# Layer-2 attention scores from two fp32r parts, two heads in the two halves of the TensorE array

**Profile.** One profiled execution on the slowest core, in us unless ns is written; L12 is line 12 of the kernel. 1 busy time (PEld: TensorE's weight loads), 2 busy tenths in 40 slices (PEclk: granted clock), 3 DMA queues, 4 the chain that ended last, 5 costly groups with the idle time before them and its releaser, 6 DMA issues.

```text
span 416.0 us, 6138 instructions; the slowest of 8 cores (401.8 to 416.0 us)
## 1 busy us (share of the span) xinstructions
PE 347.8 (84%) x2228; PEld 236.3 (57%) x2228; DVE 242.1 (58%) x504; ACT 172.8 (42%) x322; POOL 121.2 (29%) x205
## 2 busy tenths in 40 slices
PE   0561793399979969999999899999989898989894
PEld 0550762277748655866757688776656444444353
DVE  1463450368365837265425877964889597979022
ACT  1421332064427442323344345634322566666751
POOL 3274043003170625142523276432445000000000
PEclk9975776558677785885988999999999999999996
DMA  8447894564878796520511733399100660000001
GB/s 160 74 84 119 111 100 112 144 115 81 138 154 170 127 192 128 118 37 3 137 40 42 179 108 103 140 173 282 31 0 0 122 124 2 2 2 0 2 2 52
DMA packets 103313, 38.57 MB, mean 93 GB/s; under 512 B 81269, under 2 KB 99066, under 8 KB 102898
## 3 DMA queue, kind: packets, MB, share of 16 engines
q1 hardware_dynamic: 100754, 33.94, 41.7%
q10 hardware_dynamic: 2304, 4.20, 3.3%
q0 software_dynamic: 224, 0.03, 0.1%
HBM read 28.99 MB, written 9.22 MB: 92 GB/s over the span
## 4 chain that ended last, share of the span: by engine, by line
PE 57%; DMA 16%; DVE 12%; ACT 6%; SPq 4%; issue 3%; POOL 2%; ACTq 0%; POOLq 0%
PE PS L1085 31%; DMA scr_qk<-piece 6%; PE PS L1155 4%; PE PS L1156 4%; DMA piece<-scr_qk 4%; DVE nmp L879 4%; DMA piece<-scr_own 3%; ACT piece L1065 3%; PE PS L1277 3%; PE PS L1240 3%; PE PS L1264 3%; PE PS L1136 2%; SPq L524 2%; DMA piece<-in_b_o 2%; DVE piece L713 2%
## 5 line engine op out<-in xcount | busy, mean ns | idle before, releaser
L1085 PE MATMUL PS<-xb,piece 128*128 128x512 f32 (+1 forms) x336 | 87.8, 412 | 2.0 <-DVE piece L851 1.0
L1085 PEld LDWEIGHTS PS<-xb,piece 128*128 128x128 f32 x336 | 63.9, 224 | 13.5 <-DVE piece L851 1.5
L879 DVE TENSOR_REDUCE nmp<-PS 128x1 f32<-128x512 f32 (+1 forms) x96 | 53.3, 595 | 19.9 <-PE PS L1243 18.6
L1065 ACT ACTIVATE piece<-PS 128x1024 f32<-128x1024 f32 (+3 forms) x64 | 41.9, 705 | 20.8 <-PE PS L1267 13.1
L1085 PE MATMUL PS<-piece,piece 128*128 128x512 f32 (+1 forms) x216 | 45.5, 352 | 0.0
L700 POOL TENSOR_TENSOR piece<-piece,piece 128x512 fp32r<-128x512 f32 x20 | 30.1, 1504 | 44.7 <-ACT piece L1031 44.7
L1136 PE MATMUL PS<-piece,piece 104*128 104x128 bf16 x128 | 16.8, 297 | 28.1 <-DMA piece<-scr_qk 14.7
L809 DVE TENSOR_REDUCE nm<-PS 128x4 f32<-128x512 f32 x32 | 20.0, 683 | 33.1 <-PE PS L1136 33.1
L1155 PE MATMUL PS<-piece,piece 104*128 104x128 bf16 x128 | 37.5, 293 | 0.0
L1085 PEld LDWEIGHTS PS<-piece,piece 128*128 128x128 f32 x216 | 33.8, 189 | 5.7
L977 ACT ACTIVATE piece<-PS 128x512 f32<-128x512 f32 x32 | 19.0, 597 | 41.0 <-PE PS L1156 40.9
(11 more groups left out here) (148 smaller groups left out, 561.1 us busy)
## 6 DMA issues: line engine op xcount, KB each, us to landing
scr_qk<-piece SPq DMA_DIRECT2D x8, 384.0 KB, 7.5
piece<-scr_qk SPq DMA_DIRECT2D x16, 192.0 KB, 4.0
piece<-in_w_gate SPq DMA_DIRECT2D x10, 256.0 KB, 4.3
piece<-in_w_up SPq DMA_DIRECT2D x10, 256.0 KB, 3.6
piece<-in_w_down SPq DMA_DIRECT2D x10, 256.0 KB, 4.4
piece<-scr_qk SPq DMA_DIRECT2D x16, 128.0 KB, 3.6
scr_c<-piece ACTq DMA_DIRECT2D x8, 256.0 KB, 3.3
piece<-scr_c SPq DMA_DIRECT2D x8, 256.0 KB, 3.7
```

The source lines that it names most:

```text
L879: V.tensor_reduce(nmp[:, hh, i, part:part + 1], PS[:, BANK[event], 0:a_width(i, part)], AX.X, ALU.max).then_inc(s["a_maxed"], 1)
L1065: A.activation(PT[n % 2][:, 2 * p:2 * p + 2, 0:w], PS[:, 2 * p:2 * p + 2, 0:w], ACT.Exp, scale=SCALE).then_inc(s["p_ready"], 1)
L1085: last = M.matmul(to, left(a, k), right(z, k), start=start and n == 0, stop=stop and n + 1 == len(passes))
```

**Timings so far.**

| what | value |
|---|---|
| time, median of 3 runs | 415.7 us (415.33 to 416.14) |
| profiled execution, its own time | 417.78 us |
| its span, slowest core | 416.0 us (cores 401.8 to 416.0) |
| TensorE busy | 347.8 us, 84% |
| VectorE busy | 242.1 us, 58% |
| ScalarE busy | 172.8 us, 42% |
| GpSimd busy | 121.2 us, 29% |
| chain that ended last | PE 57%, DMA 16%, DVE 12%, ACT 6% |

**Task.**

```python
# layer 2, H = 16 heads of dk = 16
xn = layernorm(x)
kqv = xn @ W_kqv + b_kqv
K, Q, V = split(kqv)                       # each to (B, H, T, 16)
scores = einsum('bhtd,bhsd->bhts', Q, K)
scores = where(causal, -inf, scores)
attn = softmax(scores / sqrt(dk))
out = einsum('bhts,bhsd->bhtd', attn, V) @ W_o + b_o
x = x + out + moe(xn)                      # 8 experts, top 2, and shared ones
```

**Modification.** Keys and queries are split into two fp32r parts (high and the rest) in place of three bf16 parts. A head's stack has three blocks of 16 rows (high by high, high by rest, rest by high) and the 7 added rows: 55. Two heads lie in one column range of the stack, one from partition 0, one from partition 64, and their score matmuls read these halves. The rest is written by VectorE in one operation from PSUM; ScalarE writes only the high part. The mask matmul contracts over 64 rows, so each diagonal tile takes two. A step N serves two heads. The stack's transfers are issued by GpSimd, 12 a group, straight from fp32 data in HBM, and the rows are no longer first converted to bf16 in HBM. The order of step A alternates the two heads of a pair.

```diff
-ROWS_1 = ROWS + MAXR + OWN
+HALF = P // 2
+ADDED = MAXR + OWN
+RUNS_Q, RUNS_K = ((0, 2), (2, 1)), ((0, 1), (1, 2))
+ROWS_1 = ADDED + 3 * DK
+PAIRS = G4 // 2
-A_UNITS = [(hh, i, part) for hh in range(G4) for i in range(OWN) for part in range(...)]
+A_UNITS = [(p, s, i, part) for p in range(PAIRS) for i in range(OWN) for part in range(...) for s in range(2)]
...
-        KS = [take([G4, T], BF16) for _ in range(2)]
-        QS = [take([G4, C], BF16) for _ in range(2)]
+        KS = [take([PAIRS, T], F32R) for _ in range(2)]
+        QS = [take([PAIRS, C], F32R) for _ in range(2)]
...
+        def scores(stack_, p, s_, at, n):
+            return stack_[HALF * s_:HALF * s_ + ROWS_1, p, at:at + n]
...
 # GpSimd: constants, and the loads of the stacks
-            step.did(G.affine_select(out=mask_q[:, :], ...))
-            step.did(G.affine_select(out=mask_k[:, :], ...))
+            step.did(G.memset(ident2[:, :, :], 0.0))
+            for side in range(2):
+                for tile, compare, fill, sign in ((mask_q, ...), (mask_k, ...), (ident2, ...)):
+                    to = tile[HALF * side:HALF * (side + 1), :, :]
+                    step.did(G.affine_select(out=to, in_=to, ...))
+                elif kind == "V" and n in (1, 3) or kind == "YE":
+                    for g_ in {1: (0,), 3: (1,), 0: (2, 3)}[n]:
+                        pool.wait_ge(s[f"parts_stored{g_ // 2}"], 2 * 16)
+                        if g_ >= 2:
+                            pool.wait_ge(s["y_done"], NQ)
+                        for side in range(2):
+                            h0 = g_ % 2 * G4 + side
+                            for dst, scr, runs in ((KS[g_], scr_k, RUNS_K), (QS[g_], scr_q, RUNS_Q)):
+                                for at, n_parts in runs:
+                                    to = HALF * side + ADDED + at * DK
+                                    G.dma_start(dst[to:to + n_parts * DK, :, :], scr[...]).then_inc(stack[g_], 16)
+                            for dst, src, w in ((KS[g_], rows_k1, T), (QS[g_], rows_q1, C)):
+                                G.dma_start(dst[HALF * side:HALF * side + ADDED, :, :], ...).then_inc(stack[g_], 16)
...
 # VectorE: KS and N
-                    step.did(V.tensor_tensor(whole, whole, to[0], ALU.subtract))
-                    step.did(V.tensor_copy(to[1], whole))
-                    V.tensor_tensor(to[2], whole, to[1], ALU.subtract).then_inc(s["parts_ready"], 1)
+                    V.scalar_tensor_tensor(rest, got, bias, high.bitcast(F32), ALU.add, ALU.subtract).then_inc(s["parts_ready"], 1)
-                    step.did(V.tensor_reduce(nm[:, n, :], nmp[:, n, :, :], AX.X, ALU.max))
+                    of = slice(2 * n, 2 * n + 2)
+                    step.did(V.tensor_reduce(nm[:, of, :], nmp[:, of, :, :], AX.X, ALU.max))
...
 # ScalarE: KQ writes one output, NT copies two halves
-                    A.activation(XF[n % 2], PS[:, BANK[event], :], ACT.Identity, bias=bias)
+                    for side in range(2):
+                        at = slice(HALF * side, HALF * side + MAXR)
+                        last = A.copy(QS[g][at, n, :], PS[at, BANK[event], :])
...
 # TensorE: masks, A, S0 and S1
+            def masked_tile(to, side, mask, which):
+                at = slice(HALF * side, HALF * (side + 1))
+                return M.matmul(to, ident2[at, which, :], mask[at, which, :], start=False, stop=which == 1)
-                    last = M.matmul(PS[:, BANK[event], 0:w], QS[g][0:ROWS_1, hh, i * P:(i + 1) * P],
-                                    KS[g][0:ROWS_1, hh, part * C:part * C + w], start=True, stop=not masked)
+                    last = M.matmul(PS[:, BANK[event], 0:w], scores(QS[g], p, side, i * P, P), scores(KS[g], p, side, part * C, w),
+                                    start=True, stop=not masked)
+                    for which in range(2 * masked):
+                        last = masked_tile(PS[:, BANK[event], own:own + P], side, mask_q, which)
-                    for hh in (2 * p, 2 * p + 1):
-                        last = M.matmul(PS[:, hh, 0:C - q0], KS[g][0:ROWS_1, hh, n * P:(n + 1) * P], QS[g][0:ROWS_1, hh, q0:C],
-                                        start=True, stop=not own)
-                        if own:
-                            last = M.matmul(PS[:, hh, 0:P], identb[:, :], mask_k[:, :], start=False, stop=True)
+                    for side in range(2):
+                        last = M.matmul(PS[:, 2 * p + side, 0:C - q0], scores(KS[g], p, side, n * P, P), scores(QS[g], p, side, q0, C - q0),
+                                        start=True, stop=not own)
+                    for which in range(2 * own):
+                        for side in range(2):
+                            last = masked_tile(PS[:, 2 * p + side, 0:P], side, mask_k, which)
```

More of the change, by code:

```diff
@@ L195, in find_max @@
 def find_max(g):
-    order, of_head = [], NU // G4
+    order, of_pair = [], NU // PAIRS
     for u in range(NU):
-        hh, k = divmod(u, of_head)
+        p, k = divmod(u, of_pair)
         order.append(("A", g, u))
[L201 to L205, removed]
+        if k == 3 and p > 0:
+            order.append(("NT", g, p - 1))
+        if k == of_pair - 1:
+            order.append(("N", g, p))
+    return order + [("NT", g, PAIRS - 1)]
 LEAD = 8
@@ L318, in build @@
         identb = sb("identb", [P, P], BF16)
-        mask_q = sb("mask_q", [P, P], BF16)
-        mask_k = sb("mask_k", [P, P], BF16)
+        ident2 = sb("ident2", [P, 2, P], BF16)
+        mask_q = sb("mask_q", [P, 2, P], BF16)
+        mask_k = sb("mask_k", [P, 2, P], BF16)
         one = sb("one", [P, 1])
@@ L381, in build @@
         free[0] = 0
-        partsK = take([KD, 3, T], BF16)
-        partsQ = take([KD, 3, C], BF16)
-        KS = [take([G4, T], BF16) for _ in range(2)]
-        QS = [take([G4, C], BF16) for _ in range(2)]
+        partsK = take([KD, 2, T], F32R)
+        partsQ = take([KD, 2, C], F32R)
+        KS = [take([PAIRS, T], F32R) for _ in range(2)]
+        QS = [take([PAIRS, C], F32R) for _ in range(2)]
         vaug = take([TB, H, 32])
-        XF = [take([C]) for _ in range(2)]
         assert free[0] <= experts_at
@@ L418, in build @@
         free[0] = experts_at
-        KS += [take([G4, T], BF16) for _ in range(2)]
-        QS += [take([G4, C], BF16) for _ in range(2)]
+        KS += [take([PAIRS, T], F32R) for _ in range(2)]
+        QS += [take([PAIRS, C], F32R) for _ in range(2)]
         PT = [take([G4, C]) for _ in range(2)]
@@ L433, in build @@
         scr_c0 = nc.dram_tensor("scr_c0", (TB, Q4, 2 * KD, DK // KD, H, P // Q4), F32).ap()
-        scr_k = nc.dram_tensor("scr_k", (KD, 3, DK, H // KD, T), BF16).ap()
-        scr_q = nc.dram_tensor("scr_q", (KD, 3, DK, H // KD, C), BF16).ap()
+        scr_k = nc.dram_tensor("scr_k", (KD, 2, DK, H // KD, T), F32).ap()
+        scr_q = nc.dram_tensor("scr_q", (KD, 2, DK, H // KD, C), F32).ap()
         scr_cmb = nc.dram_tensor("scr_cmb", (E, C), F32).ap()
         scr_own = nc.dram_tensor("scr_own", (2, TG, UT), BF16).ap()
-        flat_rows, flat_in = scr_rows.rearrange("a b -> (a b)"), rows.rearrange("a b -> (a b)")
+        flat_rows = rows.rearrange("a b -> (a b)")
         K0 = (MAXR + TG) * P
@@ L592, in _ @@
                     sp.wait_ge(s["parts_ready"], n + 1)
[L593 to L608, removed]
+                    for scr, parts in ((scr_k, partsK), (scr_q, partsQ)):
+                        sp.dma_start(scr[m].rearrange("a d h t -> (d h) a t"), parts[:, m, :, :].bitcast(F32)).then_inc(s[f"parts_stored{m}"], 16)
                 elif kind == "O4" and n >= OWN:
@@ L619, in _ @@
             for side in range(2):
-                own = flat_in[side * K0 + MAXR * P:(side + 1) * K0].rearrange("(r t g) -> r t g", t=TG, g=GT)
+                own = flat_rows[side * K0 + MAXR * P:(side + 1) * K0].rearrange("(r t g) -> r t g", t=TG, g=GT)
                 G.dma_start(scr_own[side].rearrange("r (t b) -> r t b", b=Q4), own[:, :, 0:Q4]).then_inc(s["own_stored"], 16)
-            G.dma_start(scr_rows, rows).then_inc(s["rows_stored"], 16)
             G.memset(one[:, :], 1.0)
@@ L701, in _ @@
                                     ALU.subtract).then_inc(s["hlow_ready"], 1)
+                elif kind == "V" and n in (1, 3) or kind == "YE":
[8 more added lines that the diff above has]
+                                    to = HALF * side + ADDED + at * DK
+                                    G.dma_start(dst[to:to + n_parts * DK, :, :],
+                                                 scr[g_ // 2, 0:n_parts, :, h0:h0 + G4 - 1:2, :].rearrange("a d p t -> (a d) p t")).then_inc(stack[g_], 16)
+                            for dst, src, w in ((KS[g_], rows_k1, T), (QS[g_], rows_q1, C)):
+                                G.dma_start(dst[HALF * side:HALF * side + ADDED, :, :],
+                                             src.unsqueeze(1).to_broadcast([ADDED, PAIRS, w])).then_inc(stack[g_], 16)
                 elif kind == "KQ" and n == 0:
```

(49 more changed lines are left out.)

38 lines of the change are left out of this document (17 added, 21 removed).

**Predicted.** Up to 280 us TensorE was taken to bound; in attention, TensorE and VectorE were both busy. 415.7 - 5.4 - 2 - 1 + 1 = 408.3 us; likeliest 408.5, 8 times in 10 between 400 and 417.

**After the run.** Change in run time: +5.4%.

The changed kernel takes 438.84 us (median of 4 runs, 437.44 to 439.49) where the kernel before takes 415.92 us beside it: a ratio of 1.0542, 95% interval 1.0505 to 1.0578. It is slower by 22.9 us. The forecast was 408.5 us, 400 to 417. Where some executions of a kernel fell in the slower of the chip's two states, the time and the ratio given for it are of the others alone.

What follows compares the result with a forecast made beforehand.

Steps and rivals of the forecast that it cites:

- The experts' slack should swallow most; I charge 1 us: Beside the last experts: GpSimd issues 48 stack loads in order, each batch of 12 holding it about 8 us; 1 us lost.
- Beside the experts I allow 1 us gained: Where layer 2's keys and queries are made: work off VectorE and ScalarE is mostly off the path; 1 us gained.
- 1.8 us a group less, 5.4 us over the three groups: Attention: pairing heads halves VectorE's small ending operations, saving 1.8 us a group, 5.4 us over three groups with maxima.
- The last group 2 us better: Attention's last group, which has no maxima: TensorE 2 us better; about even while maxima run.
- The way to the other side: Attention: halves do not overlap, 32 more masks add 3.1 us a group, 12.5 in all; about 421 us; slower: 0.17.

**Why the prediction was wrong.**

**What decided it.** The kernel became 22.9 us slower (438.84 against 415.92) because TensorE was made to pause in two places, and behind these pauses it ran at half clock: behind the first on every core, behind the second on some. In points of 1% of the time before (about 4.2 us each) the loss was 5.4. Loading the first stack early took 2.0 of them off, moving the last transposition of a group 1.8, both together 3.7, about 15.5 us. The main cause is these pauses with their clock. 1.7 points (1.0 to 2.4) remain; leaving half of the mask matmuls out as well brought them to 0.8 (0.35 to 1.2), with intervals that overlap, and part of them is half clock that is still there.

**"The experts' slack should swallow most; I charge 1 us" failed.** The forecast priced the time that GpSimd spends on issuing the stacks' loads (it spent 13 us in one piece on 24 issues) and asked who needs GpSimd. It left out when the data lands. The first score matmul of group 0 stood 7.37 us idle with nothing else allowed ahead of it in program order; the six products behind it took 2.93 instead of 1.55 us. On the median core the stretch from the last key unit to the first score took 23.5 instead of 15.9 us and the next one, to the experts' output, 44.7 instead of 40.9: 11 us against 1 us forecast. With the stack loaded early 8 of the 11 went away.

**"Beside the experts I allow 1 us gained" did not show.** VectorE's busy time from 200 to 280 us fell from 53.44 to 39.94 us, and TensorE, busy over 97% of the time there before and after, set the pace. With both pauses gone, even the cores whose clock held needed 58.6 us from the last key unit to the experts' output, against 56.8 before.

**Not the queue alone.** I also took the move to GpSimd's queue for the culprit. With that move alone the kernel before took 417.81 us, ratio 1.0017 (0.9976 to 1.0059), and its first score waited at most 2.1 us. The fp32 stacks of two groups came as 1408 packets, 2.71 MB, whose time was 24.6 us of the 16 engines; the bf16 ones came as 736 packets, 2.53 MB, with 13.5 us. The form of the stacks is thus the likely reason that the first one was late, and not shown to be the only one: beside it, the hardware queue moved 1.85 MB in the changed kernel and 0.87 MB in the other. The three bf16 parts and the two fp32 parts are about equal in bytes; each half of the array now needs its own, smaller loads. The move itself comes with the type: the Trainium skill, "DMA: Bandwidth & Descriptors", section "SWDGE vs HWDGE vs iDMA", says that a float32r destination always counts as a cast and that a cast can be issued from GpSimd only. This case's trace agrees as far as it goes: all of the fp32r stacks' packets are in the software queue.

**The clock was left out.** The forecast put TensorE's clock at nothing; it had stood at 1.00 all through the attention. Ending two heads together makes the wait for VectorE at the end of groups 0 and 1 1.63 us long where it was 1.27 us, and behind such waits the granted clock went to 0.50 for 10 to 14 us while TensorE was nearly always busy. The first group, when hit, took 26.9 us instead of 23.75. It does not fall behind each one: it fell behind 3 of 16 such pauses in the changed kernel, and behind 20 of 48 when two kernels are counted in that differ from it only in when stacks are loaded. Nor does the length decide: a pause of 1.06 us at the end of group 2 was followed by half clock on seven of eight cores, and 24 pauses of 1.25 to 1.27 us in the kernel before on none. What else decides stays open. As the time is that of the slowest core, the core that is hit most sets it: from the last key unit to the last copy of the attention's output the changed kernel took 151.6 us on the median core and 159.4 on the slowest, where the kernel before took 140.3 to 140.8 on all. With the transposition moved behind two score matmuls no core lost its clock in those places, and the slowest core came down to 153.6 us while the median rose to 152.8. The Trainium skill, "TensorE: Matmul & The Clock Gate", Part 1, says "the default state is throttled, and activity releases the throttle". That falls follow pauses here agrees with it; the release came late, as TensorE was busy 4.00 of 4.00 us at 0.50 twice in a row before it.

**"1.8 us a group less, 5.4 us over the three groups" was right in work and wrong in time.** The saving came from ending two heads with one set of small VectorE operations. VectorE's busy time in group 1 fell from 17.08 to 15.36 us, by 1.7 us. The group itself took 20.15 instead of 21.0 us at full clock, and the three groups together gained 2.2 us on an undisturbed core, not 5.4. The work was halved in number but bunched: the pair's ending stood right before the transposition that waits for it. With that transposition moved the same group took 18.9 us, 2.1 us less than before, and with the first stack early as well the three groups took 60.9 us on the core hit least, against 65.2: 4.3 us less. The gain was there, behind a wait. How much of it is the move's own is not shown, as the kernel before has that wait too and was not tried with its transposition moved.

**"The last group 2 us better" failed.** It was to gain from score matmuls of two heads running side by side in the two halves of the array. At full clock it took 15.42 us against 15.37; mostly it took 16.4 to 17.9 us at a partly halved clock. The halves do overlap, as forecast. Two 512-column score matmuls, before one after the other and after side by side, in the timeline:

```profile
390.91 0.60 PE L1264 MATMUL PS<-piece,piece 103*128 103x512 bf16 x2 [0.31 <-ACT piece L1065]
```

```profile
375.77 0.49 PE L1279 MATMUL PS<-piece,piece 55*128 55x512 f32 x2
```

That is 0.11 us saved on a pair, and the weight loads grew from 98 to 186 ns at full clock. The Trainium skill, "TensorEngine Tiling (Array Packing)", section "Key Properties", says that different tiles can load and multiply in parallel; the trace agrees, the gain is small. And TensorE's throughput does not bound a group: with half of the mask matmuls left out, groups 0 and 1 were 0.5 and 0.3 us faster at full clock.

**The way to the other side was named by the wrong mechanism.** It was to be 421 us, because the halves did not overlap and the added masks cost 3.1 us a group, 12.5 us. (Its sum also kept the 2 us that rest on the overlap.) They overlap, and the added masks cost 0.3 to 0.5 us a group at full clock. That the time did go up is no merit of that rival.

**What to carry to other kernels.**

When a change moves a transfer or widens its type, look for the first instruction in program order that needs it, and count the DMA engines' time and what else they carry then, not bytes or the issuer's time alone: here a stack with 1.8 times the packets' time at nearly equal bytes landed late and opened a 7 us hole in a TensorE that had been 99% busy. When steps are merged to save overhead, keep other work between the merged step and whoever waits for it: 1.7 us of work saved a group gave 0.85 us, and 2.1 us once the waiter was moved behind two score matmuls. In a kernel whose TensorE runs at full clock, price a new pause by what the clock does after it, on the core that is hit most and not on the median one.

**What was not expected of the hardware.**

A pause of 1.6 us in an otherwise busy TensorE was followed by half clock for 10 to 14 us in 20 of 48 cases, and a pause of 1.06 us by 3 to 10 us of half clock in 7 of 8, while 24 pauses of 1.25 to 1.27 us in the kernel before were not, each in the executions that were profiled. TensorE was as busy as ever in the half-clock stretch (4.00 of 4.00 us at 0.50).

Loading the bf16 stacks through the software queue behind GpSimd in place of the hardware queue left the kernel's time as it was to within the measurement (1.0017, 0.9976 to 1.0059), with issues of 0.5 to 0.6 us each, though the first score matmul then waited up to 2.1 us.
